# Rotated q and k in four-head halves, and half of the rounding squares on VectorE

## The chip, the cores and the metric

The kernel runs on all 8 cores of one Trainium2 chip. Each core works on one sequence of the batch of 8 by itself and exchanges nothing with the others. The metric is the device time in microseconds of the slowest core; lower is better. The profile comes from one execution, seen on its slowest core.

## The reference, cut to what matters

Per core, x is 2048 tokens by 1024 features. Four layers follow each other: a selective scan with 16 states, a structured linear layer, causal attention with 16 heads of 64, and a gated feed-forward layer whose inputs and weights are rounded to FP4 in blocks of 16. The change touches the attention's rotation and the rounding:

```python
theta = pos[None, None, :, None] * INV_FREQ[None, None, None, :] * scale[None, :, None, None]
cos, sin = (jnp.cos(theta), jnp.sin(theta))
# _rotate, for q and for k
x1 = x[..., 0::2]
x2 = x[..., 1::2]
rx1 = x1 * cos - x2 * sin
rx2 = x1 * sin + x2 * cos
...
scores = jnp.einsum('bhqd,bhkd->bhqk', q, k) / math.sqrt(D_HEAD)
...
# FP4: blocks of 16 along the last dim
scale = jnp.max(jnp.abs(xb), axis=-1, keepdims=True) / 6.0
xn = xb / scale
idx = jnp.searchsorted(_MID, jnp.abs(xn))
q = _GRID[idx] * jnp.sign(xn) * scale
```

## The kernel before

Each engine has its own program, written out in order, and they meet through semaphores. The stages are: an opening (normalised x, the tables of cosine and sine, constants), the scan (256 steps), the second half of a second normalisation, the stage of q, k and v, attention, gate and up, and down. After the scan, after the normalisation and after the stage of q, k and v there is a fence at which all five programs meet; DMAs that must have landed are waited for by SyncE ahead of it.

**Tables.** ScalarE makes cosine and sine as [128 partitions x 2048] bf16 for four heads at a time (q = 0 to 3); the first two in the opening, the last two at the start of the normalisation. VectorE makes a negated sine (`negate_vector`, L312), and SyncE stores cosine twice, sine and negated sine, 16 DMAs for each q (`tables_sync`, L347). `lnc_sync` waits for the last of them ahead of the fence.

**The stage of q, k and v** has 48 units. Units 0 to 31 are q and k: unit m makes 128 output rows (two heads) of one half of the tokens (1024), with 16 matmuls (`qk_unit`, L1306). ScalarE evicts it to `raw` (L1375), which has two slots. A head's 64 rows are its 32 even and its 32 odd features. SyncE copies each group of 32 rows of `raw` to the place of its partner in `swp`, in 4 DMAs of 64 KB (L1486). VectorE then forms raw times cosine, swp times sine, and their sum into `qT` or `kT` (`qk_rotate`, L1400, L1401 and L1403). ScalarE squares the result (`qk_square`, L1363) and TensorE sums the squares of each head with 8 small matmuls (`qk_norms`), for a bound on the scores. ScalarE's eviction of unit m waits for the rotation of unit m-2, and TensorE's unit m for the eviction of m-2. Units 32 to 47 are v (`v_unit`, L1332). VectorE works out the bound at units 38, 42 and 44 (L1434 to 1459).

**The rounding** is a chain of steps, one for each block [128 x 1024] f32: 16 of normalised x, 68 of weights (NQ = 84), then 48 of the feed-forward's hidden values. In step p VectorE takes block p's maxima and reciprocals (`q_head`: L1091, L1093, L1096), GpSimd multiplies by them (`q_norm`, L1104), ScalarE squares block p-1 into PSUM (`q_square`, L1113), VectorE rounds block p-1 in two operations (`q_round`, L1119 and L1123), and GpSimd scales it back (L1140). SyncE loads block p+1 (p+2 from block 24 on) once block p-2 is rounded. The blocks of x are also normalised by ScalarE (`xn_scalar`, L1185), two blocks ahead of VectorE's rounding, and that waits for the load. Where the steps lie among the units is written by hand: `qkv_steps` spreads the first 24 evenly over the 48 units, `att_steps` the other 60 over attention in proportion to the work. Every engine does its part of a step at the same unit number in its own program.

**Attention** goes through 320 units of 128 keys by 512 queries for two heads, in four slices of the queries with 4, 8, 12 and 16 units to each pair of heads. TensorE makes the scores (L1529), masks the diagonal (L1533), and two units later multiplies by v (L1550) and sums the probabilities (L1553). ScalarE takes the exponential of each unit (L1609), one result to a pair of heads (L1585), and its squares of the rounding. GpSimd normalises the results (L1649). Gate and up follow on TensorE without a fence.

Of the kernel before, what the change touches and what calls it, by code (L numbers as in the profile page):

```python
# [19 lines left out]
HF = T // 2  # L20
# [15 lines left out]
def host_constants():  # L36
# [7 lines left out]
    o2 = np.zeros((128, 2), dtype=BF)  # L44
    o2[0:64, 0] = 1
    o2[64:128, 1] = 1
    c["ones2"] = o2
# [12 lines left out]
def qk_perm():  # L60
    perm = np.arange(3072)
    for sec in range(2):
        for h in range(NH):
            base = sec * 1024 + h * 64
            perm[base:base + 64] = base + np.concatenate([np.arange(0, 64, 2), np.arange(1, 64, 2)])
    return perm


def prep_weights(ws):
# [35 lines left out]
    ("mneg", (128, 256), BF16), ("ones2", (128, 2), BF16), ("ones128", (128, 128), BF16),  # L105
# [9 lines left out]
    ("cos_scr", (NH, 2, 32, T), BF16), ("sin_scr", (NH, 2, 32, T), BF16),  # L115
# [10 lines left out]
    ("w_bdt", 128, 8, F32, 8480), ("c_cv", 128, 8, F32, 8512), ("c_ones2", 128, 2, BF16, 8544),  # L126
# [37 lines left out]
    ("cos_t", 128, 2 * HF, BF16, 157 * K), ("sin_t", 128, 2 * HF, BF16, 161 * K), ("raw", 128, 2 * HF, BF16, 165 * K),  # L164
    ("swp", 128, 2 * HF, BF16, 169 * K), ("sq_s", 128, 2 * HF, BF16, 1280), ("nm", 128, 128, F32, 5376),
# [63 lines left out]
CONST_SP = [("ident_f32", "c_identf"), ("mneg", "c_mneg"), ("ones2", "c_ones2"), ("ones128", "c_ones128"),  # L229
# [80 lines left out]
def negate_vector(P, dve, k):  # L310
    dve.wait_ge(P.sem("tab_done"), 2 * k + 2)
    dve.tensor_scalar(table_half(P, "nsin", k), table_half(P, "sin", k), -1.0, None,  # L312
                      Alu.mult).then_inc(P.sem("tab_neg"), 1)


# [22 lines left out]
def tables_sync(P, sp, q):  # L338

    for scr, tile, b in (("cos_scr", "cos", 0), ("cos_scr", "cos", 1), ("sin_scr", "sin", 1), ("sin_scr", "nsin", 0)):  # L340
        if tile == "nsin":
            sp.wait_ge(P.sem("tab_neg"), 2 * q + 2)
        else:
            sp.wait_ge(P.sem("tab_done"), 4 * q + 4)
        rows = P.t[f"{tile}{q}"]
        for h in range(4):
            sp.dma_start(out=P.d[scr][4 * q + h, b], in_=rows[32 * h:32 * h + 32, :]).then_inc(P.sem(f"tab_out{min(q, 2)}"), 16)  # L347
# [95 lines left out]
def lna_vector(P, dve):  # L443
    for i in range(8):
        lna_stats(P, dve, i)
        if i == 1:
            turns_vector(P, dve)
            for k in range(4):
                angle_vector(P, dve, k)
    negate_vector(P, dve, 0)  # L450
    negate_vector(P, dve, 1)
    lna_norm(P, dve, 0)
    lna_norm(P, dve, 1)
    negate_vector(P, dve, 2)
    negate_vector(P, dve, 3)
# [9 lines left out]
    dve.wait_ge(P.sem("tab_out0"), 256)  # L465
# [101 lines left out]
def lna_scalar(P, act):  # L567
# [647 lines left out]
def lnc_sync(P, sp):  # L1215
# [6 lines left out]
    sp.wait_ge(P.sem("tab_out2"), 512)  # L1222


def lnc_vector(P, dve):
    for g in range(2, 4):
# [15 lines left out]
        negate_vector(P, dve, 2 * g)  # L1242
        negate_vector(P, dve, 2 * g + 1)
# [22 lines left out]

def qkv_steps(m):

    return range((m * KD + 47) // 48, ((m + 1) * KD + 47) // 48)


def wqk_load(P, pool, dc, qks):
    for qk in qks:
        if dc >= 2:
            pool.wait_ge(P.sem("qk_mm"), 4 * (dc - 2) + 2 * qk + 2)
        pool.dma_start(out=slot(P.t["wqk"], 2 * (dc % 2) + qk, 1024),
                       in_=P.d["w_qk"][(qk * 8 + dc) * 128:(qk * 8 + dc + 1) * 128, :]
                       ).then_inc(P.sem(f"wqk_in{dc % 2}"), 16)
# [6 lines left out]
def qkv_gpsimd(P, pool):  # L1285
    for m in range(48):
        if m % 4 == 2 and m // 4 + 2 < 8:
            wqk_load(P, pool, m // 4 + 2, (0,))
# [9 lines left out]
def qk_unit(P, pe, m):  # L1298
    t = P.t
    dc, qk, hf = m // 4, m // 2 % 2, m % 2  # L1300
    pe.wait_ge(P.sem(f"wqk_in{dc % 2}"), 16 * (2 * (dc // 2) + 2))
    if m >= 2:
        pe.wait_ge(P.sem("qk_evicted"), m - 1)
    for kc in range(8):
        for j in range(2):
            mm = pe.matmul(P.bank(2 * (m % 2) + j), slot(t["wqk"], 2 * (dc % 2) + qk, 1024)[:, kc * 128:(kc + 1) * 128],  # L1306
                           t["xn2T"][:, kc * T + hf * HF + j * 512:kc * T + hf * HF + (j + 1) * 512],
# [4 lines left out]
def qk_norms(P, pe, w):  # L1312
    dc, qk, hf = w // 4, w // 2 % 2, w % 2
    pe.wait_ge(P.sem("qk_squared"), w + 1)
    for tt in range(8):
        col = qk * 256 + (hf * 8 + tt) * 16 + 2 * dc
        mm = pe.matmul(P.ps[:, 6 * 512 + col:6 * 512 + col + 2], slot(P.t["sq_s"], w % 2, HF)[:, tt * 128:(tt + 1) * 128],
                       P.t["c_ones2"][:], start=True, stop=True)
# [18 lines left out]
def qkv_tensor(P, pe):  # L1337
    t = P.t
    for m in range(48):
# [4 lines left out]
        if 4 <= m < 36:  # L1344
            qk_norms(P, pe, m - 4)
# [12 lines left out]
def qk_square(P, act, w):  # L1358
    dc, qk, hf = w // 4, w // 2 % 2, w % 2
    act.wait_ge(P.sem("rot_done"), w + 1)  # L1360
    if w >= 2:
        act.wait_ge(P.sem("qk_norm"), w - 1)
    act.activation(slot(P.t["sq_s"], w % 2, HF), P.t["kT" if qk else "qT"][:, dc * T + hf * HF:dc * T + (hf + 1) * HF],  # L1363
                   Act.Square).then_inc(P.sem("qk_squared"), 1)


def qkv_scalar(P, act):
    t = P.t
    xn_scalar(P, act, 0)
    for m in range(48):  # L1370
        if m < 32:
            act.wait_ge(P.sem("qk_mm"), m + 1)
            if m >= 2:
                act.wait_ge(P.sem("rot_done"), m - 1)
            act.copy(slot(t["raw"], m % 2, HF), P.bank(2 * (m % 2), 2)).then_inc(P.sem("qk_evicted"), 1)  # L1375
        else:
            vh, kp = (m - 32) // 8, m % 8
            act.wait_ge(P.sem("v_mm"), m - 31)
            act.copy(t["v_s"][:].rearrange("p (k h m) -> p k h m", k=16, h=16)[:, 2 * kp:2 * kp + 2, 8 * vh:8 * vh + 8, :],
                     P.bank(2 * (m % 2), 2).rearrange("p (k h m) -> p k h m", k=2, h=8)).then_inc(P.sem("v_evicted"), 1)  # L1380
        if 3 <= m < 35:
            qk_square(P, act, m - 3)
# [646 lines left out]
```

## Time and profile before

| | us |
|---|---|
| median of 3 runs | 1917.06 (1915.32 to 1919.09) |
| the profiled execution's own time | 1919.01 |
| its span, slowest core | 1917.5 |
| spans of the eight cores | 1898.7 to 1917.5 |
| busy in the span: TensorE, VectorE, ScalarE, GpSimd | 1544.2, 1440.2, 1138.7, 1095.5 |
| granted TensorE clock, mean of the core | 0.913 of full speed |

A share of busy time over the whole span says little here, since each stage has another limit; the profile is read stage by stage, by the busy time in stretches, by who waits for whom, and by the timeline. Times in the views are microseconds from the span's start, and mean durations are of one instruction. The execution's own time is 1.5 us above its span.

### The profile page before, as it was taken

What the parts mean: (1) busy time and instruction counts of PE and PEld (TensorE: products, weight loads), DVE (VectorE), ACT (ScalarE), POOL (GpSimd) and SP (SyncE); (2) the same over time, 40 slices, a digit from 0 to 9 for tenths busy, and PEclk for the clock granted to TensorE, in tenths of its full rate; (3) what the DMA queues carried; (4) which work ended last, traced back from release to release, by engine and by line L of the source; (5) the groups of instructions that cost most, each with busy time, mean ns of one, the idle gap of its engine ahead of it and who ended that gap; (6) DMA issues with size and microseconds to landing.
All of it is one profiled execution on the core that took longest, in us unless ns stands there. A gap on an engine that the chain in (4) does not pass through costs nothing.

```text
span 1917.5 us, 31661 instructions; the slowest of 8 cores (1898.7 to 1917.5 us)
## 1 busy us (share of the span) xinstructions
PE 1544.2 (81%) x9667; PEld 740.3 (39%) x9667; DVE 1440.2 (75%) x1324; ACT 1138.7 (59%) x1528; POOL 1095.5 (57%) x581
## 2 busy tenths in 40 slices
PE   4577777777778727678988788787799999999999
PEld 4344444444444423233422222222244445644444
DVE  6999999999999975688857777777668888761111
ACT  5688888778778854455457989999823333320000
POOL 0299999999999912343545766665546555540000
PEclk9799999889888868898966988999899999999999
DMA  5820011612111266876433544478648522458553
GB/s 143 217 63 23 23 39 30 109 46 63 37 34 45 45 197 140 206 197 177 116 110 112 148 133 136 122 164 185 139 103 154 120 60 54 87 115 186 147 127 92
DMA packets 240759, 213.15 MB, mean 111 GB/s; under 512 B 143185, under 2 KB 189746, under 8 KB 240050
## 3 DMA queue, kind: packets, MB, share of 16 engines
q1 hardware_dynamic: 235794, 202.27, 41.6%
q0 software_dynamic: 4032, 8.72, 2.9%
q8 instruction: 82, 1.34, 0.3%
q14 instruction: 83, 0.68, 0.1%
q10 hardware_dynamic: 768, 0.14, 0.0%
HBM read 119.98 MB, written 58.39 MB: 93 GB/s over the span
## 4 chain that ended last, share of the span: by engine, by line
PE 38%; DVE 17%; issue 16%; ACT 12%; DMA 7%; DVEq 4%; SPq 3%; POOL 1%; ACTq 1%; POOLq 0%
PE ps L1772 13%; DVE h_s L1029 11%; PE ps L1901 7%; ACT prob L1609 5%; DMA swp<-raw 3%; PE ps L1529 3%; PE ps L1550 3%; PE ps L1892 2%; PE ps L1332 2%; ACT dA_s L891 2%; ACT ps L1113 2%; PE ps L1553 2%; PE ps L742 1%; SPq L1486 1%; PE ps L734 1%
## 5 line engine op out<-in xcount | busy, mean ns | idle before, releaser
L1049 POOL TENSOR_TENSOR hc_s<-h_s,C_b 128x1024 bf16<-128x1024 f32 x256 | 549.8, 2149 | 120.4 <-DVE h_s L1029 101.5
L1140 POOL TENSOR_TENSOR q_w<-q_r,q_am 128x1024 bf16<-128x1024 f32 (+1 forms) x132 | 246.5, 1867 | 161.1 <-DVE q_r L1123 151.5
L1609 ACT ACTIVATE prob<-ps,shf_p 128x1024 bf16<-128x1024 f32 (+1 forms) x320 | 300.1, 996 | 42.6 <-PE ps L1533 28.2
L891 ACT ACTIVATE dA_s<-delta_b,w_acol 128x1024 bf16<-128x1024 bf16 x256 | 289.8, 1138 | 53.6 <-DVE h_s L1029 53.3
L1029 DVE TENSOR_TENSOR_SCAN h_s<-dA_s,carry,ps 128x1024 f32<-128x1024 bf16 x128 | 289.1, 2322 | 7.9 <-PE ps L734 6.7
L1029 DVE TENSOR_TENSOR_SCAN h_s<-dA_s,ps 128x1024 f32<-128x1024 bf16 x128 | 280.7, 2264 | 7.8 <-PE ps L734 4.9
L734 PE MATMUL ps<-diag,uT_s 128*128 128x128 bf16 x2048 | 171.0, 231 | 138.1 <-DVE h_s L1029 136.2
L1104 POOL TENSOR_TENSOR q_v<-q_v,q_rs 128x1024 f32<-128x1024 f32 (+1 forms) x84 | 158.7, 1889 | 209.2 <-DVE q_rs L1096 209.2
L734 PEld LDWEIGHTS ps<-diag,uT_s 128*128 128x128 bf16 x2048 | 136.0, 104 | 242.6 <-issue 233.1
L1119 DVE SCALAR_TENSOR_TENSOR q_v<-ps,q_v 128x1024 f32<-128x1024 f32 (+1 forms) x132 | 150.1, 1137 | 97.4 <-ACT ps L1113 97.4
L1529 PE MATMUL ps<-qT,kT 64*128 64x512 bf16 (+3 forms) x640 | 127.5, 390 | 83.9 <-ACT prob L1609 74.8
L1772 PE MATMUL ps<-wg_b,xqT 128*128 128x512 bf16 (+1 forms) x768 | 168.9, 362 | 9.5 <-DVE hh_s L1824 8.9
L1123 DVE SCALAR_TENSOR_TENSOR q_r<-ps,q_v 128x1024 f32<-128x1024 f32 (+1 forms) x132 | 155.2, 1176 | 19.1 <-issue 0.5
L1772 PE MATMUL ps<-wu_b,xqT 128*128 128x512 bf16 (+1 forms) x768 | 169.3, 363 | 0.0
L742 PE MATMUL ps<-hc_s,c_identb 128*128 128x512 bf16 x512 | 165.7, 415 | 2.9 <-POOL hc_s L1049 2.9
L1807 ACT ACTIVATE g_s<-ps 128x512 f32<-128x512 f32 (+1 forms) x96 | 53.3, 560 | 181.9 <-PE ps L1772 107.3
L1901 PE MATMUL ps<-wd_b,hq_t 128*128 128x512 bf16 x704 | 156.4, 379 | 2.1 <-DMA hq_t<-hq_scr 2.1
L1113 ACT ACTIVATE ps<-q_v 128x1024 f32<-128x1024 f32 (+1 forms) x132 | 131.3, 994 | 41.6 <-DVE q_r L1123 22.9
L1933 DVE TENSOR_TENSOR x_t<-x_t,ps 128x512 f32<-128x512 f32 x32 | 22.0, 687 | 178.1 <-PE ps L1892 150.5
L1104 POOL TENSOR_TENSOR q_v<-hh_s,q_rs 128x1024 f32<-128x1024 f32 (+1 forms) x48 | 85.8, 1787 | 91.9 <-DVE q_rs L1096 91.9
L1550 PE MATMUL ps<-prob,v_s 128*64 128x512 bf16 (+3 forms) x640 | 133.1, 411 | 5.0 <-ACT rcp_s L1593 1.9
L1306 PE MATMUL ps<-xn2T,wqk 128*128 128x512 bf16 x512 | 130.0, 414 | 2.8 <-SPq L219 2.8
(162 smaller groups left out, 2293.7 us busy)
## 6 DMA issues: line engine op xcount, KB each, us to landing
q_v<-w_gate SPq DMA_DIRECT2D x22, 512.0 KB, 3.9
q_v<-w_up SPq DMA_DIRECT2D x22, 512.0 KB, 4.0
hq_scr<-q_w SPq DMA_DIRECT2D x40, 256.0 KB, 2.3
xa<-x SPq DMA_DIRECT2D x16, 512.0 KB, 12.0
C_b<-c_scr SPq DMA_DIRECT2D x32, 256.0 KB, 10.3
xp_s<-x SPq DMA_DIRECT2D x16, 512.0 KB, 4.8
x_scr<-xp_s SPq DMA_DIRECT2D x16, 512.0 KB, 3.3
q_v<-x_scr SPq DMA_DIRECT2D x16, 512.0 KB, 4.8
```

Of the source, the lines that this page charges most:

```text
L734: mm = pe.matmul(P.ps[:, at:at + 128], slot(P.t["uT_s"], u % 2, HF)[:, j * 128:(j + 1) * 128], P.t[f"diag{u // 8}"][:, (n * 8 + j) * 128:( ...
L742: mm = pe.matmul(P.bank(4 + k), P.t["c_identb"][:], slot(P.t["hc_s"], s % 5, HF)[:, k * 512:(k + 1) * 512], start=False, stop=(s % 16 == 15))
L891: act.activation(slot(P.t["dA_s"], s % 3, HF), slot(P.t["delta_b"], u % 2, HF), Act.Exp, scale=P.t["w_acol"][:, u % 8 * 16 + n:u % 8 * 16 ...
L1029: dve.tensor_tensor_scan(slot(t["h_s"], s % 3, HF), slot(t["dA_s"], s % 3, HF), P.bank(2 * (s % 2), 2), 0.0 if u < 8 else t["carry"][:, dc ...
L1049: pool.tensor_tensor(slot(P.t["hc_s"], s % 5, HF), slot(P.t["h_s"], s % 3, HF), slot(P.t["C_b"], n, HF), Alu.mult).then_inc(P.sem("sc_hc"), 1)
L1104: pool.tensor_tensor(blocks(q_place(P, k)[:, 0:w], w), blocks(src, w), rs, Alu.mult).then_inc(P.sem("q_v"), 1)
L1140: pool.tensor_tensor(blocks(slot(P.t["q_w"], k % 3, 1024)[:, 0:w], w), blocks(slot(P.t["q_r"], k % 2, 1024)[:, 0:w], w), am, Alu.mult).the ...
L1529: mm = pe.matmul(P.bank(2 * (V % 2) + hh)[:, lo:512], t["kT"][r, dc * T + kt * 128:dc * T + (kt + 1) * 128], t["qT"][r, dc * T + c * 512 + ...
L1550: pe.matmul(P.bank(4)[64 * hh:64 * hh + 64, lo:512], t["v_s"][:, at:at + 64], slot(t["prob"], (2 * V + hh) % 8, 512)[:, lo:512], start=(kt ...
L1609: act.activation(both_heads(slot(P.t["prob"], V % 4, 1024), lo), both_heads(P.bank(2 * (V % 2), 2), lo), Act.Exp, bias=P.t["shf_p"][:, g:g ...
L1772: mm = pe.matmul(P.bank(b)[:, 0:w], t["xqT"][:, kc * T + tt * 128:kc * T + (tt + 1) * 128], slot(t[tile], s % 2, 4096)[:, kc * 512:kc * 51 ...
L1901: mm = pe.matmul(P.bank(2 * (tt % 4) + hf), t[f"hq_t{tt % 3}"][:, fc * 128:(fc + 1) * 128], t["wd_b"][:, fc * 1024 + hf * 512:fc * 1024 + ...
```

## The change

A q or k unit now holds one half (even or odd features) of four heads: unit m is half m % 2 of the tokens' half m // 2 % 2, and q and k alternate by `j` = m // 4. An even and an odd unit form a pair w. The columns of the weights are permuted for it on the host (`qk_perm`). VectorE rotates a pair at once, without moved rows, and SyncE then moves the result from `rot` to `qT` and `kT`, 8 DMAs of 64 KB for a pair. Negated sines are gone, and each table is stored in 2 DMAs. Tables are loaded once for 8 units instead of once for 4. The squares are taken from `rot`, and the sums of them by 16 matmuls of 4 columns to a pair. The first 32 units hold 12 steps of the rounding and the last 16 another 12 (before: 16 and 8). In attention the blocks of odd number from 25 to 83 (30 of the 60) are squared by VectorE.

```diff
 def tables_sync(P, sp, q):
-    for scr, tile, b in (("cos_scr", "cos", 0), ("cos_scr", "cos", 1), ("sin_scr", "sin", 1), ("sin_scr", "nsin", 0)):
...
-        for h in range(4):
-            sp.dma_start(out=P.d[scr][4 * q + h, b], in_=rows[32 * h:32 * h + 32, :]).then_inc(...)
+    sp.wait_ge(P.sem("tab_done"), 4 * q + 4)
+    for scr, tile in (("cos_scr", "cos"), ("sin_scr", "sin")):
+        sp.dma_start(out=P.d[scr][128 * q:128 * q + 128, :], in_=P.t[f"{tile}{q}"][:]).then_inc(...)
...
+def by_vector(k):
+    return KD <= k < NQ and k % 2 == 1
+def squares_to(k):
+    return sum(not by_vector(i) for i in range(k + 1))
 def q_square(P, act, k, w, sq):
+    if by_vector(k):
+        return
...
 def q_round(P, dve, k, w, sq):
-    dve.wait_ge(P.sem("q_sq"), k + 1)
+    if by_vector(k):
+        dve.wait_ge(P.sem("q_v"), k + 1)
+        dve.wait_ge(P.sem("q_rounded"), k)
+        dve.scalar_tensor_tensor(sq, v, F_S * F_S, v, Alu.mult, Alu.mult)
+        dve.drain()
+    else:
+        dve.wait_ge(P.sem("q_sq"), squares_to(k))
...
+def steps_to(m):
+    return (3 * m + 7) // 8 if m <= 32 else 12 + (3 * (m - 32) + 3) // 4
 def qkv_steps(m):
-    return range((m * KD + 47) // 48, ((m + 1) * KD + 47) // 48)
+    return range(steps_to(m), steps_to(m + 1))
...
 # qkv_scalar
-            if m >= 2:
-                act.wait_ge(P.sem("rot_done"), m - 1)
-            act.copy(slot(t["raw"], m % 2, HF), ...)
+            if m >= 4:
+                act.wait_ge(P.sem("rot_done"), m // 2 - 1)
+            act.copy(slot(t["raw"], m % 4, HF), ...)
...
+def qk_rotate(P, dve, w):
+    dve.wait_ge(P.sem("qk_evicted"), 2 * w + 2)
+    dve.wait_ge(P.sem(f"rot_tab{hf}"), 32 * (w // 4 + 1))
+    dve.tensor_tensor(even_s, even, sin, Alu.mult)
+    dve.tensor_tensor(odd_s, odd, sin, Alu.mult)
+    dve.tensor_tensor(even, even, cos, Alu.mult)
+    dve.tensor_tensor(odd, odd, cos, Alu.mult)
     dve.drain()
+    if w >= 2:
+        dve.wait_ge(P.sem(f"rot_moved{w % 2}"), 128 * (w // 2))
+        dve.wait_ge(P.sem("qk_squared"), 2 * w - 2)
+    dve.tensor_tensor(slot(t["rot"], 2 * w % 4, HF), even, odd_s, Alu.subtract)
+    dve.tensor_tensor(slot(t["rot"], (2 * w + 1) % 4, HF), odd, even_s, Alu.add).then_inc(P.sem("rot_done"), 1)
 # qkv_vector
-        if 1 <= m < 33:
-            qk_rotate(P, dve, m - 1)
+        if 2 <= m < 34 and m % 2 == 0:
+            qk_rotate(P, dve, m // 2 - 1)
...
+def rot_move(P, sp, w):
+    sp.wait_ge(P.sem("rot_done"), w + 1)
+    for odd in range(2):
+        for h in range(4):
+            sp.dma_start(out=P.t["kT" if qk else "qT"][row:row + 32, col:col + HF],
+                         in_=slot(P.t["rot"], (2 * w + odd) % 4, HF)[32 * h:32 * h + 32, :]
+                         ).then_inc(P.sem(f"rot_moved{w % 2}"), 16)
 def qkv_sync(P, sp):
     for m in range(48):
         for p in qkv_steps(m):
             step_sync(P, sp, p)
+        if m < 32 and m % 8 in (0, 2):
+            table_load(P, sp, m // 2)
+        if 2 <= m < 34 and m % 2 == 0:
+            rot_move(P, sp, m // 2 - 1)
```

ScalarE's eviction of v's unit 36 waits until all rotations are done and moved, since the new buffers lie in v's place.

## Rows read from the trace of the kernel before

**Rows 1.** Busy time by stage: engines' busy us (instructions), granted TensorE clock, DMA share, GB/s

```profile
723.60:915.70 192.10, 145.89 (x789) 63.32 (x790) 144.16 (x176) 94.99 (x96) 69.13 (x45) 0.89 0.73 181
915.70:970.00 54.30, 48.54 (x240) 21.96 (x238) 42.73 (x51) 23.00 (x26) 31.00 (x16) 1.00 0.36 102
...
1023.50:1106.30 82.80, 64.10 (x448) 20.39 (x448) 62.61 (x61) 72.78 (x87) 54.19 (x31) 0.88 0.50 141
1106.30:1227.70 121.40, 97.36 (x642) 28.76 (x640) 93.56 (x91) 111.85 (x125) 77.62 (x45) 0.89 0.47 133
1227.70:1387.30 159.60, 123.60 (x828) 36.95 (x826) 116.83 (x120) 147.01 (x161) 97.08 (x57) 0.94 0.68 155
1387.30:1917.50 530.20, 514.68 (x2496) 243.76 (x2496) 275.46 (x369) 97.54 (x147) 183.45 (x107) 1.00 0.49 114
```

**Rows 2.** Tile swp: who waited for it, in us and times

```profile
  ACT raw L1375: 66.4, 14
  DVE raw L1400: 39.9, 12
```

**Rows 3.** Timeline, 718 to 735 us: start, us, engine, line, operation, [idle before]

```profile
718.67 0.75 DVE L312 TENSOR_SCALAR nsin<-sin 128x1024 bf16<-128x1024 bf16 x2
...
720.21 1.93 ACT L1254 COPY xn2T<-ps 128x1024 bf16<-128x1024 bf16 x2 [0.33 <-PE ps L471]
...
723.79 11.40 PE L1306 MATMUL ps<-xn2T,wqk 128*128 128x512 bf16 x40 [2.77 <-SPq L219]
...
733.56 1.01 ACT L1375 CAST raw<-ps 128x1024 bf16<-128x1024 f32 x1 [1.30 <-PE ps L1306]
```

**Rows 4.** Timeline of 754 to 763 us, all engines

```profile
754.72 0.68 DVE L1400 TENSOR_TENSOR raw<-raw,cos_t 128x1024 bf16<-128x1024 bf16 x1
...
756.69 1.21 DVE L1091 TENSOR_REDUCE q_am<-q_v 128x64 f32<-128x1024 f32 x1
...
757.70 1.23 ACT L1185 ACTIVATE q_v<-q_v,nmr,rstd 128x1024 f32<-128x1024 f32 x1
...
759.96 1.23 DVE L1123 SCALAR_TENSOR_TENSOR q_r<-ps,q_v 128x1024 f32<-128x1024 f32 x1
760.63 2.41 SPq L1486 DMA_DIRECT2D swp<-raw  x4
...
761.33 1.93 POOL L1140 TENSOR_TENSOR q_w<-q_r,q_am 128x1024 bf16<-128x1024 f32 x1 [0.44 <-DVE q_r L1123]
761.61 2.19 DVE L1400 TENSOR_TENSOR raw<-raw,cos_t 128x1024 bf16<-128x1024 bf16 x1 [0.43 <-DMA swp<-raw]
```

**Rows 5.** DMA issues of 723.6 to 970: count, KB each, median us to landing

```profile
q_v<-x_scr SPq DMA_DIRECT2D x15, 512.0 KB, 4.7
```

**Rows 6.** Timeline of VectorE, 919 to 969 us

```profile
919.98 1.21 DVE L1091 TENSOR_REDUCE q_am<-q_v 128x64 f32<-128x1024 f32 x1
...
925.24 1.21 DVE L1091 TENSOR_REDUCE q_am<-q_v 128x64 f32<-128x1024 f32 x1
...
951.75 1.75 DVE L1450 TENSOR_TENSOR mh<-mh 64x1 f32<-64x1 f32 x1
...
968.02 0.19 DVE L1424 TENSOR_TENSOR shf_p<-shf_s 128x32 f32<-128x32 f32 x1
```

**Rows 7.** Waits of the attention stage, 970.0 to 1387.3

```profile
DVE q_v L1119 <- ACT ps L1113: 82.2, 42, 6.9
PE ps L1529 <- ACT prob L1609: 74.8, 82, 3.7
```

**Rows 8.** Timeline of ScalarE, 986 to 999 us

```profile
986.41 1.03 ACT L1113 ACTIVATE ps<-q_v 128x1024 f32<-128x1024 f32 x1
987.36 1.47 ACT L1609 ACTIVATE prob<-ps,shf_p 128x768 bf16<-128x768 f32 x2
...
992.93 1.48 ACT L1609 ACTIVATE prob<-ps,shf_p 128x768 bf16<-128x768 f32 x2
...
998.69 1.03 ACT L1113 ACTIVATE ps<-q_v 128x1024 f32<-128x1024 f32 x1
```

More of the change, by code:

```diff
@@ L60, in qk_perm @@
 def qk_perm():
[L61 to L66, printed above, removed]
+    return np.array([qk * 1024 + (4 * quad + h) * 64 + 2 * i + odd for quad in range(4) for qk in range(2)
+                     for odd in range(2) for h in range(4) for i in range(32)] + list(range(2048, 3072)))
 def prep_weights(ws):
@@ L338, in tables_sync @@
 def tables_sync(P, sp, q):
[L340 to L347 removed]
+    sp.wait_ge(P.sem("tab_done"), 4 * q + 4)
+    for scr, tile in (("cos_scr", "cos"), ("sin_scr", "sin")):
+        sp.dma_start(out=P.d[scr][128 * q:128 * q + 128, :], in_=P.t[f"{tile}{q}"][:]).then_inc(P.sem(f"tab_out{min(q, 2)}"), 16)
 def tt_tensor(P, pe):
@@ L1286, in qkv_gpsimd @@
     for m in range(48):
-        if m % 4 == 2 and m // 4 + 2 < 8:
+        if m % 4 == 3 and m // 4 + 2 < 8:
             wqk_load(P, pool, m // 4 + 2, (0,))
@@ L1304, in qk_unit @@
     for kc in range(8):
-        for j in range(2):
-            mm = pe.matmul(P.bank(2 * (m % 2) + j), slot(t["wqk"], 2 * (dc % 2) + qk, 1024)[:, kc * 128:(kc + 1) * 128],
-                           t["xn2T"][:, kc * T + hf * HF + j * 512:kc * T + hf * HF + (j + 1) * 512],
+        for i in range(2):
+            mm = pe.matmul(P.bank(2 * (m % 2) + i), slot(t["wqk"], 2 * (j % 2) + odd, 1024)[:, kc * 128:(kc + 1) * 128],
+                           t["xn2T"][:, kc * T + hf * HF + i * 512:kc * T + hf * HF + (i + 1) * 512],
                            start=(kc == 0), stop=(kc == 7))
@@ L1343, in qkv_tensor @@
             v_unit(P, pe, m - 32)
-        if 4 <= m < 36:
-            qk_norms(P, pe, m - 4)
+        if 6 <= m < 38 and m % 2 == 0:
+            qk_norms(P, pe, m // 2 - 3)
         if m == 41:
@@ L1372, in qkv_scalar @@
             act.wait_ge(P.sem("qk_mm"), m + 1)
-            if m >= 2:
-                act.wait_ge(P.sem("rot_done"), m - 1)
-            act.copy(slot(t["raw"], m % 2, HF), P.bank(2 * (m % 2), 2)).then_inc(P.sem("qk_evicted"), 1)
+            if m >= 4:
+                act.wait_ge(P.sem("rot_done"), m // 2 - 1)
+            act.copy(slot(t["raw"], m % 4, HF), P.bank(2 * (m % 2), 2)).then_inc(P.sem("qk_evicted"), 1)
         else:
@@ L1475, in qkv_sync @@
             step_sync(P, sp, p)
-        if m < 32:
-            s = m % 2
-            if m // 2 % 2 == 0:
-                if m >= 4:
-                    sp.wait_ge(P.sem("rot_done"), m - 1)
-                table_load(P, sp, m)
-            sp.wait_ge(P.sem("qk_evicted"), m + 1)
-            if m >= 2:
-                sp.wait_ge(P.sem("rot_done"), m - 1)
-            for g in range(4):
-                sp.dma_start(out=slot(t["swp"], s, HF)[32 * g:32 * g + 32, :],
-                             in_=slot(t["raw"], s, HF)[32 * (g ^ 1):32 * (g ^ 1) + 32, :]).then_inc(P.sem(f"rot_swapped{s}"), 16)
+        if m < 32 and m % 8 in (0, 2):
+            table_load(P, sp, m // 2)
+        if 2 <= m < 34 and m % 2 == 0:
+            rot_move(P, sp, m // 2 - 1)
+    for i in range(2):
+        sp.wait_ge(P.sem(f"rot_moved{i}"), 1024)
 def unit0(g):
```

117 lines of the change are left out of this document (52 added, 65 removed).

## The prediction, made before the change was run

> **What bounds the kernel now.** I read the busy time by stage first, since the change touches four stages and leaves the rest alone. Gate, up and down run from 1387.3 to the end with TensorE busy 514.7 of 530.2 us at full clock [rows 1]; nothing there is edited, so that time stays and an earlier end of attention arrives at the end unchanged. The same holds for the scan. In the q and k part of the next stage no engine is full: of 192.1 us TensorE has 145.9, VectorE 144.2, ScalarE 95.0, GpSimd 69.1 [rows 1]. So the part is held by waits, and who waited for the swapped rows shows for which: VectorE stood 39.9 us for the copies, and ScalarE's evictions stood 66.4 us for the rotations that free `raw` [rows 2]. It is a ring: evict, copy, rotate, evict, with two slots. In attention ScalarE is busy 147.0 of the last slice's 159.6 us, 111.9 of 121.4 in the third [rows 1]; TensorE waits 74.8 us for its exponentials, and VectorE waits 82.2 us for its squares [rows 7]. There ScalarE is the bound and VectorE has time to spare.
>
> **The change, part by part.** All of it is summed against the profiled execution, 1919.0 us, which is 1.95 above the median.
>
> Opening: two pairs of negations go, 0.75 us a pair on VectorE by the pair in the normalisation [rows 3]. One is on the path to the scan. Between 0 and 1.5 I take 0.7. The 28 saved DMA issues lie in SyncE's queue behind work that ScalarE and VectorE hide, so 0.
>
> Normalisation: its last pair of negations ends at 719.42, its last store follows, and the fence opens TensorE at 723.79, while ScalarE's last eviction ended at 722.14 [rows 3]. Without store and negation the fence hangs on ScalarE, which itself comes one pair (0.7) earlier: 722.14 - 0.7 + some 0.3 = 721.8. Between 0.7 and 2.8 I take **2.0**. ScalarE's evictions are late next.
>
> Rotation: before, a unit takes three VectorE operations, 754.72 to 756.69, 2.0 us [rows 4]; now a pair takes six, four multiplications and two sums of the same shape, so 4.0 us: the same. The copies leave the path, but as many DMAs, eight to a pair, now follow it. The small matmuls of the norms are 16 to a pair as before, and are priced at nothing while VectorE is slower than TensorE; at TensorE's 145.9 for 32 units, 4.6 a unit with its slow-clock stretches, that cover is thin. Table loads halve: 0.
>
> What sets the pace then? Take eight units, which hold four rotations and three steps. A step costs VectorE 756.69 to 761.19, 4.5 us. The rotation that follows a step meets GpSimd's scaling: the multiplication at 761.61 took 2.19 us instead of 0.68 while GpSimd worked from 761.33 [rows 4], 1.5 more. So VectorE needs 4 x 4.0 + 3 x 4.5 + 3 x 1.5 = 34.0 us. One wait remains that I think is in series. In SyncE's queue the load for a step at unit 5 of the eight stands behind the eight moves of the pair before it. From that rotation's end: 8 x 0.60 us of issue (2.41 for four [rows 4]), 4.7 to land [rows 5], 1.2 to normalise [rows 4], and then ScalarE must still do two evictions and a square, some 1.0 each (1.01 [rows 3]), before the rotation after next can start: 13.7 us. VectorE has a step and a rotation to do meanwhile, 10.0. So 3.7 us are lost per eight units. The loads of the other two steps land during rotations. Cycle: **37.7 us**, 4.7 a unit.
>
> The first rotation follows the eviction of unit 1, which ended at 734.57 [rows 3], 2.0 earlier now: 732.6. Then a cycle without its first rotation and step (37.7 - 8.5 = 29.2), three full ones (113.1) and a last rotation (4.0): the last ends at 878.9. Behind it twelve steps instead of eight lie beside v. Back to back a step there takes 5.26 us, 919.98 to 925.24 [rows 6], so 63.1, and the bound's small operations, of which the longest took 1.75 [rows 6], some 5.5 in all. VectorE is done at 947.5; before it was at 968.2 [rows 6]. That is 20.7, of which 2.0 is counted: **18.7 us**. TensorE's sixteen units of v need 16 x 3.5, and lie beside this. So the four steps that move to v cost 21 us there and take back a good part of what the ring gives. Lower bound of the gain: the cycle that the part had, 192.1/4 less some, so -5; upper bound: no stall, 33.5.
>
> Attention: 30 of 60 squares leave ScalarE. In the first slice a pair of heads with a square took 6.52 us (986.41 to 992.93) and one without took 5.76 (992.93 to 998.69): 0.76 saved where TensorE's clock is at its lower level (1.2 GHz) and it is nearly full. Elsewhere a square takes 0.95 of ScalarE's queue (986.41 to 987.36) [rows 8]. 3 x 0.76 + 27 x 0.95 = 28.0 us at most. VectorE takes over 30 operations of some 1.2 us plus a drain, 1.3. In the last slice that makes 12 x (5.26 + 5.26 + 1.3) + 3.3 for the reciprocal of the sums = 145.1 us of the 148.2 that are left after ScalarE's saving; in the other two it is as near, 3.1 us of room in each. So VectorE becomes the second bound at once. Some squares will be held by GpSimd: nothing shows this operation beside GpSimd, and its bounds are 0 and one GpSimd operation, 1.93 [rows 4]. I take 0.6 on average: 27 x 0.6 - 9.3 of room = 7 us given back. Attention gains **21.0 us**, between -3 and 28.
>
> Here the chip's notes speak against the change. The small multiplication of two SBUF values at 951.75 took 1.75 us for a single element a row [rows 6], so it stood for something. The Trainium skill, "SBUF — State Buffer", section "Who interferes with whom", says that a VectorE instruction with two SBUF inputs contends with a GpSimd one that reads SBUF, and that whichever started first holds the pair to its end. By that rule the new square, with both inputs in SBUF, contends where the old rounding operations, with one input in PSUM, do not. The trace agrees at 761.61 and 951.75. Its result is the second rival.
>
> Sum: 0.7 + 2.0 + 18.7 + 21.0 = 42.4. 1919.0 - 42.4 = 1876.6, and against the median 1875.
>
> **The rivals.**
> 1. VectorE is never starved in q and k and no square is held: 4 x 3.7 + 7 = 22 less, 1853. For it: `raw` now has four slots. Against: SyncE's fixed order.
> 2. The squares are held: 1.5 us each, as the multiplication at 761.61 was. 27 x 1.5 - 9.3 = 31 given back in attention, 24 more than I took: 1899. For it: rows 4 and 6. Against: the square follows the reciprocal directly, when GpSimd has mostly finished, so GpSimd should be the one that waits.
> 3. The loads behind the moves land in twice the time, as queues of 64 KB pieces may make them: 4 x 4.7 = 19 more, 1894.
> 4. **Slower.** The whole chain of moves, load, normalisation and eviction is in series for each of the three steps of a cycle, not for one: place, SyncE's queue in units 0 to 31; price, 3 x (5.5 + 13.7) = 57.6 a cycle, 19.9 x 4 = 80 more, 1955. It turns the sign from a cycle of 37.7 + 42.4/4 = 48.3 us on, 16.1 a step. Against it: two of the three loads are asked for a whole rotation ahead.
> 5. The change does not do what it says, for instance because the pairs still wait for their partners as units did: 1917. Hardly possible, since no copy stands ahead of a rotation any more.
>
> **How the numbers follow.** Forecast 0.50; rivals 0.17, 0.14, 0.12, 0.05, 0.02. A measurement of this kernel can tell about 0.2%, 4 us, from no change. Faster: the forecast and the first three rivals nearly whole, 0.91; same 0.03; slower 0.06. The forecast's own range is 1865 to 1888; the range that holds the time 8 times in 10 takes in rivals 1 to 3, 1850 to 1902.
>
> **What would show it.** The first rotation near 732.6 and the last ending near 879, with a pause of some 3.7 us in VectorE once in eight units; ScalarE's evictions waiting for rotations far less than 66.4 us; VectorE's work beside v ending near 947; attention in 396 us instead of 417, its VectorE waits for ScalarE's squares far below 82.2 us; square operations of 1.2 us, some up to 3. Gate, up and down still 530 us. It is wrong if the q and k part takes more than 170 us, if the squares take over 2 us on average, or if the last stages grow.

## The result and the profile after

| | before | after |
|---|---|---|
| median, us | 1918.07 of 4 runs (1915.32 to 1919.96) | 1889.74 of 4 (1885.65 to 1982.47) |
| ratio | | 0.9849 [0.9830, 0.9867], so 1.5% faster |
| profiled execution: own time, span | 1919.01, 1917.5 | 1885.65, 1884.1 |
| spans of the eight cores | 1898.7 to 1917.5 | 1868.4 to 1884.1 |

The run at 1982.47 was a disturbed one: it is counted in the median and the range and left out of the ratio (without it the median is 1888.21), and so it is with such runs in the experiments below. The forecast was 1875, by itself 1865 to 1888, and 1850 to 1902 with its rivals. So the kernel gained 28 us where 42 were forecast, and the question is what the other 14 were.

First the stages. The stretches below lie between the first or last TensorE instructions of each part, in us; the median is over the eight cores of the profiled execution. This table is worked out from the trace of each core.

| | opening, scan, normalisation | q and k | v | q, k, v with its end | attention | rest |
|---|---|---|---|---|---|---|
| before, median core | 723.8 | 171.9 | 62.6 | 239.9 | 414.9 | 526.1 |
| before, the slowest core (6) | 723.8 | 178.6 | 63.8 | 247.6 | 414.4 | 527.4 |
| after, median core | 720.6 | 148.0 | 83.6 | 237.2 | 389.6 | 526.3 |
| after, the slowest core (4) | 724.7 | 149.4 | 83.9 | 238.6 | 389.7 | 526.8 |

Attention gave 25.3 us between the median cores, all that lies ahead of q and k 3.2 (2.2 of it from the start of the scan on), and the stage of q, k and v only 2.7: q and k fell by 24, v rose by 21. In that v column 8.4 us lie between TensorE's last matmul of q and k and its first of v (2.9 before), on core 4 nearly all of it a wait for an eviction to `raw` (8.3). The busy time by stage, in the columns of [rows 1], for the slowest core:

```profile
724.70:888.70 164.00, 131.72 (x720) 59.54 (x734) 126.44 (x155) 83.08 (x84) 54.61 (x37) 0.87 0.64 162
888.70:958.00 69.30, 57.34 (x287) 25.69 (x291) 60.40 (x68) 33.78 (x36) 43.65 (x23) 0.93 0.48 138
...
1207.40:1353.00 145.60, 120.34 (x814) 36.13 (x812) 132.07 (x133) 134.81 (x147) 105.77 (x57) 0.95 0.71 170
1353.00:1884.10 531.10, 513.49 (x2468) 244.48 (x2512) 274.77 (x369) 98.19 (x149) 184.62 (x108) 1.00 0.47 113
```

In the last slice of attention VectorE is now as busy as ScalarE, 132.1 and 134.8 of 145.6 us. Gate, up and down are what they were.

**The wait that stayed.** Who waited for `raw` in the q and k part (compare [rows 2], where ScalarE stood 66.4 us for rotations and VectorE 39.9 us for the copies):

```profile
  DVE rot_t L1409: 25.6, 5
  PE ps L1307: 22.9, 3
```

No rotation waits for a moved row any more. VectorE waits five times for an eviction: once at the start, then once in every eight units. The timeline of VectorE around the third of these five waits (start, us, engine, line, operation, idle before):

```profile
790.64 0.68 DVE L1418 TENSOR_TENSOR rot<-raw,rot_t 128x1024 bf16<-128x1024 bf16 x1
...
796.38 0.68 DVE L1409 TENSOR_TENSOR rot_t<-raw,sin_t 128x1024 bf16<-128x1024 bf16 x1
796.98 2.42 DVE L1410 TENSOR_TENSOR rot_t<-raw,sin_t 128x1024 bf16<-128x1024 bf16 x1
...
801.43 0.68 DVE L1418 TENSOR_TENSOR rot<-raw,rot_t 128x1024 bf16<-128x1024 bf16 x1
805.69 0.69 DVE L1409 TENSOR_TENSOR rot_t<-raw,sin_t 128x1024 bf16<-128x1024 bf16 x1 [3.58 <-ACT raw L1378]
```

and what SyncE and ScalarE did in the same stretch:

```profile
796.55 0.53 SPq L1159 DMA_DIRECT2D q_v<-x_scr  x1
...
801.52 1.24 ACT L1182 ACTIVATE q_v<-q_v,nmr,rstd 128x1024 f32<-128x1024 f32 x1 [7.75 <-DMA q_v<-x_scr]
...
802.67 0.99 ACT L1378 CAST raw<-ps 128x1024 bf16<-128x1024 f32 x1
...
804.52 1.00 ACT L1378 CAST raw<-ps 128x1024 bf16<-128x1024 f32 x1
```

The rotation ends at 791.3; its eight moves fill SyncE's queue until 796.5; only then is the step's load issued, and it lands at 801.5. ScalarE stands 7.75 us for it with two evictions behind it, so VectorE, which did a step and a rotation meanwhile, stands 3.58 us. From the end of one rotation to the start of the next but one that is 14.4 us (forecast 13.7), and the wait was forecast as 3.7. The five waits are 6.8 us at the start, then 7.1, 3.6, 3.8 and 4.4.

**Attention.** Its waits and the new group, to be read against [rows 7]:

```profile
PE ps L1549 <- ACT prob L1629: 53.4, 63, 4.5
POOL q_v L1083 <- DVE q_rs L1075: 45.1, 38, 5.5
...
DVE q_v L1116 <- ACT ps L1104: 18.3, 14, 6.0
...
ACT ps L1104 <- DVE q_r L1120: 7.9, 4, 3.4
```

```profile
L1083 POOL TENSOR_TENSOR q_v<-q_v,q_rs 128x1024 f32<-128x1024 f32 (+1 forms) x60 | 136.1, 2268 | 45.1 <-DVE q_rs L1075 45.1
...
L1112 DVE SCALAR_TENSOR_TENSOR ps<-q_v 128x1024 f32<-128x1024 f32 (+1 forms) x30 | 40.3, 1344 | 0.1
L1104 ACT ACTIVATE ps<-q_v 128x1024 f32<-128x1024 f32 (+1 forms) x31 | 31.5, 1015 | 7.9 <-DVE q_r L1120 7.9
```

VectorE's wait for squares fell from 82.2 to 18.3 us and TensorE's wait for exponentials from 74.8 to 53.4. The 30 squares cost VectorE 1.34 us each. The first of these rows is GpSimd's multiplication by the reciprocals; before, in the same columns, it was

```profile
L1104 POOL TENSOR_TENSOR q_v<-q_v,q_rs 128x1024 f32<-128x1024 f32 (+1 forms) x60 | 112.4, 1874 | 42.9 <-DVE q_rs L1096 42.9
```

So 23.7 us more for the same 60 operations, 0.79 us for each square on VectorE. The timeline of 1204 to 1212 us, VectorE and GpSimd, shows how:

```profile
1204.22 1.93 POOL L1137 TENSOR_TENSOR q_w<-q_r,q_am 128x1024 bf16<-128x1024 f32 x1 [0.55 <-DVE q_r L1120]
1205.22 0.98 DVE L1072 TENSOR_SCALAR q_am<-q_am 128x65 f32<-128x65 f32 x1
1206.11 1.26 POOL L1669 TENSOR_TENSOR avT<-av_s,rcp_b 128x512 bf16<-128x512 f32 x1
...
1206.75 1.72 DVE L1112 SCALAR_TENSOR_TENSOR ps<-q_v 128x1024 f32<-128x1024 f32 x1
1207.34 2.91 POOL L1083 TENSOR_TENSOR q_v<-q_v,q_rs 128x1024 f32<-128x1024 f32 x1
```

The square begins at 1206.75 while GpSimd works until 1207.37, and takes 1.72 instead of 1.2 us. GpSimd's next operation begins at 1207.34 inside the square, which ends at 1208.47; it takes 2.91 instead of 1.93. Each of the two is longer by about the part of the other that it overlaps: 0.5 us for an overlap of 0.6, and 1.0 for one of 1.1.

### The profile page after: what moved, and what is told of

The parts are those of the page before. It is cut to its first block, busy times and chain, and to the rows that moved or that the text cites. A ratio compares the mean times of both kernels' runs of the same rounds, so it can differ in the third digit from the quotient of the medians.

```text
span 1884.1 us, 31311 instructions; the slowest of 8 cores (1868.4 to 1884.1 us)
## 1 busy us (share of the span) xinstructions
PE 1534.0 (81%) x9536; PEld 743.9 (39%) x9667; DVE 1478.3 (78%) x1346; ACT 1111.9 (59%) x1498; POOL 1120.8 (59%) x581
## 3 DMA queue, kind: packets, MB, share of 16 engines
q8 instruction: 82, 1.34, 0.3%
## 4 chain that ended last, share of the span: by engine, by line
PE 40%; DVE 20%; issue 16%; ACT 10%; DVEq 7%; DMA 3%; POOL 1%; SPq 1%; ACTq 1%; POOLq 0%
PE ps L1792 13%; DVE h_s L1008 12%; PE ps L1921 8%; PE ps L1549 3%; ACT prob L1629 3%; PE ps L1570 3%; PE ps L1912 2%; PE ps L1307 2%; PE ps L1573 2%; DVEq L1071 2%; ACT dA_s L870 2%; DVEq L1117 1%; DVE q_v L1116 1%; PE ps L721 1%; PE ps L713 1%
## 5 line engine op out<-in xcount | busy, mean ns | idle before, releaser
L1083 POOL TENSOR_TENSOR q_v<-q_v,q_rs 128x1024 f32<-128x1024 f32 (+1 forms) x84 | 182.4, 2171 | 203.1 <-DVE q_rs L1075 203.1
L1549 PE MATMUL ps<-qT,kT 64*128 64x512 bf16 (+3 forms) x640 | 126.9, 388 | 63.0 <-ACT prob L1629 53.4
L721 PE MATMUL ps<-hc_s,c_identb 128*128 128x512 bf16 x480 | 160.2, 420 | 4.7 <-POOL hc_s L1028 2.9
L1307 PE MATMUL ps<-xn2T,wqk 128*128 128x512 bf16 x497 | 122.5, 404 | 25.7 <-ACT raw L1378 22.9
L1104 ACT ACTIVATE ps<-q_v 128x1024 f32<-128x1024 f32 (+2 forms) x102 | 100.8, 988 | 50.2 <-DVE q_r L1120 32.4
```

What stands on the lines that cost most here:

```text
L721: mm = pe.matmul(P.bank(4 + k), P.t["c_identb"][:], slot(P.t["hc_s"], s % 5, HF)[:, k * 512:(k + 1) * 512], start=False, stop=(s % 16 == 15))
L1083: pool.tensor_tensor(blocks(q_place(P, k)[:, 0:w], w), blocks(src, w), rs, Alu.mult).then_inc(P.sem("q_v"), 1)
L1549: mm = pe.matmul(P.bank(2 * (V % 2) + hh)[:, lo:512], t["kT"][r, dc * T + kt * 128:dc * T + (kt + 1) * 128], t["qT"][r, dc * T + c * 512 + ...
```

## The experiments

Ratios are to the kernel before, run beside it on the same chip. Stage times are medians over the eight cores of one profiled execution, as in the table above. Some of the expectations call the rounding's steps steps of the scan; the rounding's are meant.

### The halves of the change

**The squares alone**, on the kernel before:

```diff
+def by_vector(k):
+    return KD <= k < NQ and k % 2 == 1
...
 def q_round(P, dve, k, w, sq):
-    dve.wait_ge(P.sem("q_sq"), k + 1)
+    if by_vector(k):
...
+        dve.scalar_tensor_tensor(sq, v, F_S * F_S, v, Alu.mult, Alu.mult)
```

> The kernel before with the squares of the odd blocks of attention on VectorE, and nothing else of the change. Theory: attention alone shortens, by the 25 us that it lost between the two traces (median over the cores 414.9 to 389.6), so about 1893 us, and the q and k part keeps its 172 us. Rival, the squares' gain in the changed kernel came from the other edits (table stores and steps placed otherwise): 1910 or more.

Measured: 1893.28 us, 0.9877 [0.9848, 0.9906]. Attention 389.1, where before took 414.9 and after 389.6; the stage of q, k and v 237.9 against 239.9.

**Everything but the squares**, on the changed kernel:

```diff
 def by_vector(k):
-    return KD <= k < NQ and k % 2 == 1
+    return False
```

> The changed kernel with all squares back on ScalarE. Theory: attention back to about 415 us, so 1890 + 25 = 1915 us, hardly under the kernel before, since the whole rotation edit gave the q, k and v stage only 3 us over the cores' median and the table edit 2. Rival, rotation edit worth the 18.7 us that I forecast: 1897 or less.

Measured: 1912.86 us, 0.9986 [0.9971, 1.0000]. Attention 413.8, the stage of q, k and v 236.7. So the squares give 24 to 26 us of attention and the rest of the change about 3 (the upper end of its interval is no change), and the two add up. The rotation does nothing for attention.

**The tables' old work put back** into the changed kernel:

```diff
+    negate_vector(P, dve, 0)
+    negate_vector(P, dve, 1)
...
-        sp.dma_start(out=P.d[scr][128 * q:128 * q + 128, :], in_=P.t[f"{tile}{q}"][:]).then_inc(...)
+        for h in range(4):
+            sp.dma_start(out=P.d[scr][128 * q + 32 * h:128 * q + 32 * h + 32, :], in_=...)
```

> The changed kernel with the old work on the rotation's tables put back beside normalisation: the negated sine is computed again, and every q stores 16 pieces of 32 rows into four tables instead of 4 pieces. My theory: this work lies beside the last scans, where VectorE and SyncE are wanted, so the stretch from scan to normalisation goes from 640.6 back to about 642.8 us (the kernel before took 642.8), and the kernel takes 2 to 3 us more than the changed one, about 1892. Rival: it is hidden, the stretch stays at 640.6 and the time at 1890.

Measured: 1891.25 us, 0.9842 [0.9772, 0.9913]. The stretch from scan to normalisation took 643.0 us; the changed kernel takes 640.6, the kernel before 642.8. The stretch comes back by the size expected; the total of 1.5 us more is too small for its interval to tell. The other kernels agree: all that lies ahead of q and k takes 722.3 to 724.1 us in the four with the old tables and 720.0 to 721.5 in the nine with the new ones. The stage of q, k and v, which this edit leaves alone, took 240.1 here instead of 237.2, so about 3 us between two single executions is no finding in that stage.

**The split of steps alone**, on the kernel before:

```diff
 def qkv_steps(m):
-    return range((m * KD + 47) // 48, ((m + 1) * KD + 47) // 48)
+    return range(steps_to(m), steps_to(m + 1))
```

> The kernel before with nothing but the split of the last scans' steps: 12 beside q and k and 12 beside v, instead of 16 and 8 (rotation, tables and squares as before). My theory: the v part goes from 62.6 to about 83 us, as it did in the changed kernel, and the q and k part falls by little, since its step at an odd unit keeps the ring of waits as long as two steps would; so the stage takes 10 to 20 us more and the kernel about 1925 to 1935. Rival: steps are paid where they stand, q and k fall by 4 steps of 4.5 to 5 us, as much as v gains, and the kernel takes about 1918, as before.

Measured: 1940.76 us, 1.0105 [1.0073, 1.0136]: slower, and more than expected. v went from 62.6 to 82.3, and q and k did not fall at all (171.9 to 175.3) although four steps had left them. Its waits in the stage (engine, line, waited for: us, times, longest):

```profile
DVE raw L1405 <- DMA swp<-raw: 57.4, 16, 12.4
...
ACT raw L1380 <- DVE qT L1408: 34.8, 8, 6.0
...
ACT raw L1380 <- DVE kT L1408: 20.3, 4, 6.3
```

VectorE stood longer for the copies than before (57.4 against 39.9 us on the slowest cores, 57.3 against 32.5 by the median of eight): what the steps no longer took, the ring of waits took, and some us more. Why it grew by more than the steps isn't settled.

### Where the steps stand beside q, k and v

Four kernels move the steps or SyncE's work, all on the changed kernel with its 30 squares.

**The moves issued one unit later**, so that the step's load at an odd unit goes ahead of them:

```diff
 def qkv_sync(P, sp):
-        if 2 <= m < 34 and m % 2 == 0:
+        if 3 <= m < 35 and m % 2 == 1:
             rot_move(P, sp, m // 2 - 1)
```

> The changed kernel with a pair's eight moves issued one unit later in SyncE's program, behind that unit's load. Theory: the load of the step at unit 5 of eight stands behind eight moves; with them behind it ScalarE's waits for q_v (11.2, 7.8, 10.1, 10.3 us in the trace) and VectorE's four stalls that follow (7.1, 3.6, 3.8, 4.4, together 18.9 us) go: q and k part about 130 us instead of 148, total about 1872. Rival, the load is late because transfers are slow and not because of its place: no change, 1890.

Measured: 1878.51 us, 0.9818 [0.9768, 0.9868]. The stage took 230.4 instead of 237.2, and who waited for `raw` became 6.5 us instead of 25.6. But another wait came in its place. What VectorE and ScalarE waited for ahead of the operations on `raw`, first after, then this kernel:

```profile
  PE ps L1307: 37.5, 19
  ACT raw L1378: 25.6, 5
  issue: 3.0, 14
  DMA sin_t<-sin_scr: 1.2, 1
```

```profile
  PE ps L1307: 30.4, 16
  DMA sin_t<-sin_scr: 18.8, 4
  DVE rot L1418: 7.9, 4
  ACT raw L1378: 6.5, 1
```

The 19 us that VectorE no longer stands for evictions, it mostly stands for the next table of sines, 18.8 us in four waits. The named wait was real, and removing it paid less than its length, since the next transfer in SyncE's queue was nearly as late. The gain is shown by the stage, 226.3 to 231.8 us over the cores against 234.3 to 238.8; the interval of the whole time overlaps that of the changed kernel.

**The same 12 steps at even units** (0, 2 and 4 of eight instead of 0, 2 and 5), which also puts no load right behind the moves, since an even unit issues its load ahead of them:

```diff
 def steps_to(m):
-    return (3 * m + 7) // 8 if m <= 32 else 12 + (3 * (m - 32) + 3) // 4
+    return 3 * (m // 8) + min(3, (m % 8 + 1) // 2) if m <= 32 else 12 + (3 * (m - 32) + 3) // 4
```

> The changed kernel, still 12 steps beside q and k and 12 beside v, but the 12 put at the even units 0, 2 and 4 of every eight instead of 0, 2 and 5. Theory A, the place of the third step is the fault (its load stands behind moves that VectorE has only just released, and the odd unit leaves no rotation between): q and k fall from 148 to about 136 (four cycles of 34), total about 1878. Theory B, any layout of three steps to four pairs leaves VectorE short: q and k stay at 146 to 150, total 1890.

Measured: 1877.65 us, 0.9762 [0.9721, 0.9803]. The stage took 227.0. Its waits show the same replacement, 20.3 us for the table:

```profile
ACT raw L1378 <- PE ps L1307: 28.5, 17, 3.8
DVE rot_t L1409 <- DMA sin_t<-sin_scr: 20.3, 4, 7.3
```

**The old even spread**, 16 steps beside q and k and 8 beside v:

```diff
 def steps_to(m):
-    return (3 * m + 7) // 8 if m <= 32 else 12 + (3 * (m - 32) + 3) // 4
+    return (m * KD + 47) // 48
```

> The changed kernel with the steps of the rounding spread evenly over the 48 units as before (16 beside q and k, 8 beside v, instead of 12 and 12). Theory: VectorE sets the pace in both parts, so four steps of 4.5 to 6 us move with their cost: q and k 148 + 25 = 173, v 84 - 21 = 63, total 1890 to 1896. Rival, VectorE has room beside q and k and only v was overfilled: q and k grow by less than 10 us and the total falls to about 1878.

Measured: 1874.13 us, 0.9775 [0.9748, 0.9803]. q and k 154.8, v 63.1, the stage 223.6: 13.6 us less than the changed kernel. q and k hold four more steps and take only 6.8 us more, for in the changed kernel part of that time was waits; v gives back 20.5. So the rotation in four-head halves is worth 16.3 us with the old spread (239.9 to 223.6), and the new split of steps took 13.6 of them away.

That split changed two things, and the runs tell them apart. Between the changed kernel and the one with its 12 steps at even units (237.2 to 227.0) only the place of the third step differs: 10.2 us. Between that one and the even spread (227.0 to 223.6) only the four steps beside v differ: 3.4 us, hardly more than the stage varies, and the two kernels' times can't be told apart by their intervals. With the moves later the same four steps cost 5.5 us (230.4 against the 224.9 of the next kernel). So most of what the split cost came from the load at the odd unit, and not from the four steps beside v.

**Both together**, the even spread and the later moves:

> Even steps (16 and 8) and the moves one unit later. Theory: with a step at every pair VectorE is full beside q and k (rotation 4.0, step 4.5, hold 1.3 to 1.7: 9.7 to 10.2 a pair, 155 to 160), so the place of the moves no longer matters: 1874, as with even steps alone. Rival, loads still bind there (ScalarE waits 53 us for them): q and k under 150 and 1868 or less.

Its edit is the two diffs above. Measured: 1883.97 us (1872.81 to 1940.57), 0.9785 [0.9711, 0.9859]. Stage 224.9 against 223.6 with the even spread alone: the later moves bring nothing there, in the stage or in the time. With the even spread VectorE is fuller, as the q and k part of the kernel with the even spread alone shows (columns of [rows 1]): 133.3 of 157.0 us, where the same part of the changed kernel has 116.6 of 149.4.

```profile
727.40:884.40 157.00, 127.23 (x705) 57.16 (x719) 133.33 (x160) 88.24 (x89) 66.44 (x43) 0.92 0.70 178
```

### How many squares VectorE can take

Both on the kernel with the even spread, whose attention with 30 squares takes 389.7.

```diff
 def by_vector(k):
-    return KD <= k < NQ and k % 2 == 1
+    return KD <= k < NQ and k % 4 == 1
```

> Even steps, and only 15 squares on VectorE. Theory: the saving is linear in the squares moved as long as VectorE has room (0.85 us each): attention 389.6 + 12.5 = 402, total about 1887. Rival, the second half of the 30 gave little since VectorE was near its limit: attention under 396, total under 1880.

Measured with these 15: 1886.50 us, 0.9815 [0.9777, 0.9853], attention 400.4.

```diff
 def by_vector(k):
-    return KD <= k < NQ and k % 2 == 1
+    return KD <= k < NQ and k % 3 != 0
```

> Even steps, and 40 of attention's 60 squares on VectorE instead of 30. Theory: VectorE has about 12 us of waits for ScalarE's squares left in the attention stage, and 10 more squares of 1.3 us use them up, while ScalarE saves 9.5: gain at most 5, loss at most 5, so 1869 to 1879. Rival, ScalarE alone still sets attention's length: 9 us less, 1865.

Measured with these 40: 1870.78 us, 0.9732 [0.9694, 0.9771], attention 386.2. Attention is thus 413.8 with none, 400.4 with 15, 389.7 with 30 and 386.2 with 40: 0.89 and 0.71 us for each further square up to 30. What the last ten bring isn't shown. The eight cores took 382.7 to 393.2 with 40, against 387.5 to 390.5 with 30, and the core with 382.7 had a granted clock of 0.93 in this stage, the one with 393.2 had 0.86; the last kernel below, with the same 40 squares, took 391.9 (387.0 to 396.6). Why the clock differs between the cores is open. A square costs VectorE 1.44 us with 40, against 1.34 with 30. With 40 the two engines have changed places. The waits from 960 to 1345 us, in the columns as above:

```profile
ACT ps L1104 <- DVE q_r L1120: 22.4, 8, 6.1
DVE q_v L1116 <- ACT ps L1104: 3.3, 2, 3.1
```

VectorE hardly waits for ScalarE (3.3 us), and ScalarE's squares wait for VectorE's rounding (22.4).

### A try at one better

**Even spread, 40 squares, and the table's loads ahead of the step's** in SyncE's queue:

```diff
 def qkv_sync(P, sp):
     for m in range(48):
-        for p in qkv_steps(m):
-            step_sync(P, sp, p)
         if m < 32 and m % 8 in (0, 2):
             table_load(P, sp, m // 2)
+        for p in qkv_steps(m):
+            step_sync(P, sp, p)
```

> The version with even steps (16 beside q and k, 8 beside v) and 40 of 60 squares on VectorE, with one more edit: SyncE issues a unit's load of the sine and cosine table ahead of the loads for the scan's step, where it issued them behind. My theory: the 12 to 16 us gaps around pairs 3 to 5, where the rotation waited 6 to 8 us for a table's load, shrink, the q and k part goes from 156 to about 151 us and the kernel from 1871 to about 1866. Rival: the rotation then waits for the scan's own tile instead, and the time stays at 1871.

Measured: 1876.92 us, 0.9759 [0.9671, 0.9847]; the stage 223.7 against 224.4, q and k 155.1 against 156.2 where 151 was expected. The rival was nearer, though its 1871 was not reached either: no wait for the table was left (8.2 us in three before), and VectorE waited for evictions instead, while ScalarE's longest wait for a step's block grew from 6.6 to 11.6 us. What VectorE waited for ahead of the operations on `sin_t`, first with 40 squares alone, then with this edit:

```profile
  DMA sin_t<-sin_scr: 8.2, 3
  ACT raw L1378: 6.6, 1
```

```profile
  ACT raw L1378: 18.3, 5
```

The lowest time measured is then the even spread with 40 squares, 1870.78 us, 2.7% under the kernel before and 19 us under the changed one; by the intervals it can't be told from the even spread with 30, nor from this last one.

## Why the prediction was right or wrong

**Attention, 21.0 forecast, 25.3 measured** (24.7 between the slowest cores). The upper bound, 28.0 with nothing held, was nearly reached. What was mis-sized is the 7 us given back to held squares. They were worked out as 27 x 0.6 less 9.3 of room; a square took 1.34 us on average against the 1.2 of its neighbours, so 0.14 each, 4.2 for the 30, which the room covers. Squares on VectorE alone gave the same (attention 389.1).

**Rival 2, squares held 1.5 us each, 1899:** it fell in the place where it looked, and its mechanism was there. GpSimd, which works on the same block right behind the reciprocal, was the one held, 0.79 us for each square, and had time for it: it is busy 105.8 of 145.6 us in the last slice. The Trainium skill, "SBUF — State Buffer", section "Who interferes with whom", says that a VectorE instruction with two SBUF inputs contends with a GpSimd instruction that reads SBUF, and that the one that issued first keeps the shared ports to its end. The trace agrees on both sides, with 1.72 us at 1206.75 where GpSimd was first and 2.91 us at 1207.34 where VectorE was. Which side pays decides the price, and that comes from the order of the instructions in this kernel: the forecast saw it as the argument against this rival, and still took 0.6 us for each square.

**Opening and normalisation, 0.7 + 2.0 forecast, 3.2 measured** between median cores. Of the 2.2 that lie between the start of the scan and q and k, all came back (2.4) with the tables' old work. This step stood. Between the slowest cores it doesn't show (723.8 to 724.7), since core 4 reached its fence 4.1 us behind the median core.

**q, k and v, 18.7 forecast, 2.7 measured between median cores, 9.0 between the slowest.** This is the step that failed, by size, in two terms.

The first is the end that it was counted from. The forecast worked out a duration of 228.9 us for the stage (721.8 to 947.5, and 3.2 more) and took it from the 247.6 of the profiled core, while the median core of before took 239.9. Core 6 was the one whose VectorE stood longest for the copies, 39.9 us where the eight cores range from 26.2 to 39.9. A slowest core is slow for some reason in every kernel (after, core 4 was, for it reached the fence 4.1 us behind the median core), so what core 6 lost more than others in this stage is no gain that can be booked whole. 7.7 of the 16.0 us that are missing between median cores are this.

The second term is the duration itself: 237.2 for 228.9 on the median core, 238.6 on core 4, where it can be followed. The first rotation began 9.8 us after the fence, 1.0 better than forecast. The stretch to the fourth took 30.9 instead of 29.2, the twelve after it 119.3 instead of 113.1, the work beside v 71.4 instead of 68.6. One cycle, the eight units from 785.60 to 824.87, took 39.3 us: rotations with their holds 19.9 (forecast 20.5), the stall 3.6 (forecast 3.7), the three steps 5.1 + 4.9 + 4.5 = 14.5 (forecast 13.5), and a wait for a table of 1.2 (forecast 0: "Table loads halve: 0"). The stall that the forecast named was there four times, at 7.1, 3.6, 3.8 and 4.4 us, 18.9 in all for the 14.8 forecast. What else was missed is that a step in the stream can cost more than the one that was timed alone, since VectorE waits in it for ScalarE's squares (0.5 and 0.2 us in this cycle, 1.5 and 1.2 in two other steps), and that the table's load is the next thing late.

The experiments say how much hung on the stall. Without it the stage took 230.4 and 227.0, so 6.8 and 10.2 us less, where four stalls of 3.7 less would have given 222.4. A third to a half of even that length was not gained, and the waits for the table's load grew instead.

**"The four steps that move to v cost 21 us there":** the size held, 62.6 to 83.6, but not all of it is the steps' own. 5.5 us are TensorE's longer stand at the start of v (8.4 for 2.9), and in the two kernels without the stall, where 0.2 us are left of it, v took 77.6 and 77.2 with the same twelve steps. The forecast said that the split takes back "a good part of what the ring gives"; measured, it takes 13.6 of 16.3, 10.2 of them by the place of the third step. The forecast had named that place, and priced it as a stall, but did not compare it with the old spread.

**Rival 1**, VectorE never starved, 1853: VectorE idled 49.8 us in the stage on the slowest core (busy 188.8 of 238.6), so no. **Rival 3**, loads in twice the time, 1894: the loads landed in 4.5 us by the median, against 4.7 before. Its time is the nearest of all to the one measured, by chance, since its mechanism isn't there. **Rival 4**, slower, every step in series: one step in three has the series, as forecast. **Rival 5**, that the change doesn't do what it says: the copies are off the path. Their DMAs still set the pace once in eight units, through the queue.

The sum against the profiled executions: forecast 42.4, measured 33.4 between the slowest cores; 3.6 too much for opening and normalisation, 9.7 for q, k and v, 3.7 too little for attention, and 0.6 too little for the rest. The other 5.7 us to the medians are 1.6 by which the forecast was taken lower against the median, and 4.1 by which the profiled run after was faster than its median. It is in part luck that the forecast came as near as it did: attention gave more than it was given, and hid a part of what q, k and v lacked.

## What to carry to other kernels

Where work is moved from one stage to the next, price it in both with the same care, and look at the place of what is left: here each step put beside v cost 5.1 us, while leaving q and k it freed 1.7, as a late load held the pace there. With the remaining steps at places whose loads didn't stand right behind moves, the same move cost 3.5 and freed 2.6. Take the duration of a stage from the median core, not from the one that happened to end last, above all when the forecast builds the new duration from parts. A transfer queue is a chain: when the late load is moved ahead, look which load is late next before counting its whole wait as gain.

## What the runs showed of the hardware

What wasn't expected is the second line of the timeline of 1204 to 1212 us. The step's small operation on 128x65 values (`q_am`, L1072), with one tensor input, took 0.98 us instead of 0.20, from 1205.22 to 1206.20, just past the end of GpSimd's operation at 1206.15. The kernel before had it too (0.99 us at 921.26, inside the 5.26 that the forecast took for a step beside v). Its price shows beside v after the change, where two steps follow each other at 5.3 us and L1072 takes 0.99, while a step of the q and k part in which it takes 0.20 lasts 4.5. VectorE, from both stretches (the first of each pair of maxima is the start of the step, the last line is what follows it):

```profile
820.40 1.21 DVE L1070 TENSOR_REDUCE q_am<-q_v 128x64 f32<-128x1024 f32 x1
821.69 0.20 DVE L1072 TENSOR_SCALAR q_am<-q_am 128x65 f32<-128x65 f32 x1
...
824.87 0.68 DVE L1409 TENSOR_TENSOR rot_t<-raw,sin_t 128x1024 bf16<-128x1024 bf16 x1
```

```profile
930.46 1.21 DVE L1070 TENSOR_REDUCE q_am<-q_v 128x64 f32<-128x1024 f32 x1
931.75 0.99 DVE L1072 TENSOR_SCALAR q_am<-q_am 128x65 f32<-128x65 f32 x1
...
935.73 1.21 DVE L1070 TENSOR_REDUCE q_am<-q_v 128x64 f32<-128x1024 f32 x1
```

The 0.8 us between them is the whole difference of the two steps (4.47 and 5.27); at 931.75 GpSimd was at work, from 930.75 to 932.68. The Trainium skill, "SBUF — State Buffer", section "Who interferes with whom", counts `tensor_scalar` among the operations that can take the shared ports though they have a single tensor input; the trace agrees with 0.98 for 0.20.
